# A decoder layer: V's bias folded into the projection's bias, V and the first parts of Q and K written by ScalarE

## The diff under test

V is copied from its bank to `VO` by ScalarE, one instruction for two row blocks, with no bias. A column of V's bias, repeated 128 times (`bvs`), is multiplied with the projection's weights once, and VectorE adds the product to the projection's bias `bps`. GpSimd adds `bps` to `x` only after that. In the batches (but not for batch 0 at the start) ScalarE writes the first part of queries and keys from the bank, right behind `qk`, and the bank is released by that. The broadcast load of V's bias is gone; V's bias comes with that of queries and keys.

```diff
...
-def decoder_layer(nc, x, ctx_n, ctx_t, wqk_t, bqk, wv_t, bv, wp_t, bp, wr_t, w1_t, w2_t, ws1_t,
+def decoder_layer(nc, x, ctx_n, ctx_t, wqk_t, bqkv, wv_t, wp_t, bp, wr_t, w1_t, w2_t, ws1_t,
                   ws2_t, ident_d, tri_d, const_d, table_d, meta_d, pads_d, out):
...
             wqk = sb1("wqk", [P, KD, 2 * D])
-            bqks = sb1("bqks", [P, 4])
+            bqks = sb1("bqks", [P, 6])
             wv = sb1("wv", [P, KD, D])
-            bvs = sb1("bvs", [P, D])
+            bvs = sb1("bvs", [P, KD, P])
             wp = sb1("wp", [P, KD, D])
...
         rstd_done = sem("rstd_done"); norm_done = sem("norm_done"); xb_done = sem("xb_done")
+        bvs_set = sem("bvs_set"); bias_mm = sem("bias_mm"); bias_done = sem("bias_done")
         tr_done = sem("tr_done"); xnT_done = sem("xnT_done")
...
             batch_load(0)
-            for dst, src in ((ident[:], ident_d), (wqk[:], wqk_t), (bqks[:], bqk)):
+            for dst, src in ((ident[:], ident_d), (wqk[:], wqk_t), (bqks[:], bqkv)):
                 sp.dma_start(dst, src).then_inc(w_first, 16)
...
                 (wv[:], wv_t),
-                (bvs[:], bv.partition_broadcast(P)), (bps[:], bp.partition_broadcast(P)),
+                (bps[:], bp.partition_broadcast(P)),
                 (tri_f[:], tri_d), (const[:], const_d),
...
                 mm.then_inc(qkmm_done, 1)
-                return qk_done, 4 * a + i + 1
+                if isinstance(a, int) and a == 0:
+                    return qk_done, i + 1
+                return q1_done, 4 * a + i + 1
...
                 mm.then_inc(vmm_done, 1)
-                return v_done, 4 * a + 2 * i + 2
+                return v_done, 2 * a + i + 1
+
+            def project_bias(prev):
+                pe.wait_ge(bvs_set, 1)
+                misc_free(prev)
+                for k in range(KD):
+                    mm = pe.matmul(end[:, 0:D], bvs[:, k, :], wp[:, k, :],
+                                   start=(k == 0), stop=(k == KD - 1))
+                mm.then_inc(bias_mm, 1)
+                return bias_done, 1
...
                 if s == 0:
-                    pe.wait_ge(v_done, 4 * (b + 1))
+                    pe.wait_ge(v_done, 2 * (b + 1))
                 if kb == 0 and not (isinstance(b, int) and b == 0 and s == 0):
...
                     in_end = turn_max(0, 0, in_end)
+            in_end = project_bias(in_end)
             last = in_mid, in_end
...
+            def first_part(a, i):
+                act.wait_ge(scr_out[i // 2], 32 * a)
+                c = CHUNKS[i]
+                act.activation(parts[:, 0, c, :], projected(a, i)[:], ACT.Identity,
+                               bias=bqks[:, c:c + 1]).then_inc(q1_done, 1)
+
+            def copy_v(a, par, i):
+                act.wait_ge(vmm_done, 2 * a + i + 1)
+                if i == 0 and not (isinstance(a, int) and a < 2):
+                    act.wait_ge(pv_done, SLOTS * (a - 1))
+                act.activation(
+                    VO[par][:, 2 * i:2 * i + 2, :, 1:1 + HD],
+                    value_place(a, i)[:].rearrange("p (t h d) -> p t h d", t=2, d=HD), ACT.Copy
+                ).then_inc(v_done, 1)
+
             def second_part(a, i):
...
                         copy_front(b - 2, 1, s - 2)
+                    if nxt and s in (5, 6):
+                        copy_v(b + 1, 1 - par, s - 5)
                     if nxt2 and s in (7, 8):
...
                         copy_qk(1, s)
+                        first_part(1, s)
                     if isinstance(b, int) and b == 0 and 2 <= s < 6:
...
                         copy_qk(b + 2, s - 9)
+                        first_part(b + 2, s - 9)
                     if nxt2 and 11 <= s < 15:
...
                     second_part(0, i - 1)
+            act.wait_ge(init, 4)
+            for i in range(2):
+                copy_v(0, 0, i)
             act.wait_ge(x_in[1], 16)
...
-            def first_part(a, i):
-                dve.wait_ge(qk_done, 4 * a + i + 1)
-                if not (isinstance(a, int) and a == 0):
-                    dve.wait_ge(scr_out[i // 2], 32 * a)
-                apart(dve)
+            def start_first(i):
+                dve.wait_ge(qk_done, i + 1)
                 dve.tensor_copy(parts[:, 0, CHUNKS[i], :], qk[:, i % 2, :]).then_inc(q1_done, 1)
...
                                   parts[:, 1, CHUNKS[i], :], ALU.subtract).then_inc(q3_done, 1)
-
-            def copy_v(a, par, i):
-                dve.wait_ge(vmm_done, 2 * a + i + 1)
-                if i == 0 and not (isinstance(a, int) and a < 2):
-                    dve.wait_ge(pv_done, SLOTS * (a - 1))
-                for t in range(2):
-                    dve.tensor_tensor(
-                        VO[par][:, 2 * i + t, :, 1:1 + HD],
-                        value_place(a, i)[:, t * D:(t + 1) * D].rearrange("p (h d) -> p h d", d=HD),
-                        bvs[:].rearrange("p (h d) -> p h d", d=HD), ALU.add
-                    ).then_inc(v_done, 1)
...
                     for q in ahead:
-                        if isinstance(b, int) and b == 0 and 1 <= s < 5 and q == 1:
-                            first_part(1, s - 1)
-                        if nxt2 and 10 <= s < 14 and q == 1:
-                            first_part(b + 2, s - 10)
-
                         for _ in range((0, 2, 1, 1)[q] if q >= start else 0):
...
                         finish(between)
-                    if nxt and s in (5, 6):
-                        copy_v(b + 1, 1 - par, s - 5)
                     if prv2 and s == 4:
...
             dve.memset(zeros[:], 0.0).then_inc(zeros_set, 1)
+            dve.wait_ge(w_first, 16 * 3)
+            dve.tensor_copy(bvs[:], bqks[:, 4:6].unsqueeze(2).to_broadcast([P, KD, P])
+                            ).then_inc(bvs_set, 1)
             for i in range(5):
                 if i < 4:
-                    first_part(0, i)
+                    start_first(i)
                     start_rest(i)
...
             norm_offset(1)
-            dve.wait_ge(w_in, 16 * 8)
-            dve.wait_ge(init, 4)
-            for i in range(2):
-                copy_v(0, 0, i)
+            dve.wait_ge(w_in, 16 * 7)
             dve.tensor_copy(tri[:], tri_f[:]).then_inc(tri_set, 1)
...
                     split_max(0, 0)
+            dve.wait_ge(bias_mm, 1)
+            dve.tensor_tensor(bps[:], end[:, 0:D], bps[:], ALU.add).then_inc(bias_done, 1)
             batch(0, 0)
...
             def first_rest(a, i):
+                pool.wait_ge(qk_done, 4 * a + i + 1)
                 pool.wait_ge(q1_done, 4 * a + i + 1)
...
             inverse_std(0)
-            pool.wait_ge(w_in, 16 * 8)
+            inverse_std(1)
+            pool.wait_ge(bias_done, 1)
             add_bias(0)
-            inverse_std(1)
             add_bias(1)
...
         "ctx_t": chunks(turned(ctx)),
-        "wqk_t": chunks(qkv_w[:2 * D].T), "bqk": qkv_b[:2 * D].reshape(4, P).T,
-        "wv_t": chunks(qkv_w[2 * D:].T), "bv": qkv_b[2 * D:],
+        "wqk_t": chunks(qkv_w[:2 * D].T), "bqkv": qkv_b.reshape(6, P).T,
+        "wv_t": chunks(qkv_w[2 * D:].T),
         "wp_t": chunks(proj_w.T), "bp": np.asarray(L0_attn_proj_b),
```

More of the change, by code:

```diff
@@ L826, in _ @@
                 used[i % 2] = project_qk(0, i, used[i % 2])
-            pe.wait_ge(w_in, 16 * 8)
+            pe.wait_ge(w_in, 16 * 7)
             for i in range(2):
```

## The program it belongs to

```python
def attention(x, qkv_w, qkv_b, proj_w, proj_b):          # D = 256, H = 16 heads of 16
    qkv = einsum('bsd,ed->bse', x, qkv_w) + qkv_b
    q, k, v = split into heads
    attn = softmax(einsum('bhqe,bhke->bhqk', q, k) / sqrt(16))
    out = einsum('bhqk,bhke->bhqe', attn, v)             # heads side by side again
    return einsum('bsd,ed->bse', out, proj_w) + proj_b

def context_attention(q, k, v):                          # 64 rows of context a batch
    return softmax(q @ k.T * 256 ** -0.5) @ v

def experts(x):                                          # 8 experts, the best 2 for each row
    p, e = top_k(softmax(x @ w_router.T), 2); p = p / sum(p)
    return relu(x @ ws1.T)**2 @ ws2.T + sum(p[i] * (relu(x @ w1[e[i]].T)**2 @ w2[e[i]].T))

x = x + attention(layernorm(x), qkv_w, qkv_b, proj_w, proj_b)
x = x + context_attention(layernorm(x), ctx, ctx)
x = x + experts(layernorm(x))                            # x: 8 x 512 x 256, float32
```

## The kernel as it stood

| | before |
|---|---|
| time, median of 3 | 947.94 us (944.91 to 949.83) |
| the profiled execution | 944.41 us, span 942.6 us |
| PE matmul busy | 854.0 us (91%) |
| DVE busy | 657.2 us (70%) |
| ACT busy | 591.8 us (63%) |
| POOL busy | 320.9 us (34%) |
| mean granted TensorE clock | 0.966 of full speed |

### One profiled run, no edit

The page is one execution under the profiler, slowest core; times in us unless marked ns, Lnnn a source line. Parts: engine busy times, 40 slices in busy tenths (PEclk is TensorE's granted clock), DMA queues, the critical chain, the costliest instruction groups (busy, mean ns, idle before and its releaser), DMA issues. The chain is left out here.

```text
span 942.6 us, 17677 instructions
## 1 busy us (share of the span) xinstructions
PE 854.0 (91%) x5232; PEld 514.9 (55%) x5232; DVE 657.2 (70%) x1551; ACT 591.8 (63%) x1259; POOL 320.9 (34%) x325
## 2 busy tenths in 40 slices
PE   4599999989999999999999999989966999999887
PEld 2223324435444443533543444436965999999887
DVE  4678687687878878777777787784673566664445
ACT  3236676666666667666666756887552677776544
POOL 1103211220264155126326303316365445554310
PEclk9679999999999999999999999999987899999989
DMA  3724942123135133314514513205322555453992
GB/s 115 175 53 119 206 108 69 51 85 75 48 119 97 37 96 104 78 51 131 89 42 133 121 47 133 77 13 147 128 80 68 152 155 140 142 142 109 262 249 92
DMA packets 103938, 102.15 MB, mean 108 GB/s; under 512 B 26646, under 2 KB 97558, under 8 KB 103574
## 3 DMA queue, kind: packets, MB, share of 16 engines
q1 hardware_dynamic: 91046, 78.93, 32.7%
q0 software_dynamic: 12800, 22.10, 8.4%
HBM read 59.68 MB, written 41.24 MB: 107 GB/s over the span
## 5 line engine op out<-in xcount | busy, mean ns | idle before, releaser
L1411 DVE TENSOR_REDUCE mneg<-bank 128x1 f32<-128x512 f32 x512 | 335.5, 682 | 110.3 <-PE bank L619 108.0
L1124 ACT ACTIVATE probs<-bank 128x512 f32<-128x512 f32 x512 | 284.1, 602 | 192.9 <-PE bank L674 191.3
L619 PE MATMUL bank<-KS,QS 96*128 96x512 bf16 x512 | 201.9, 396 | 25.8 <-DVE mneg L1411 15.4
L674 PE MATMUL bank<-QS,KS 98*128 98x512 bf16 x512 | 195.4, 384 | 2.0 <-ACT probs L1124 1.7
L687 PE MATMUL bank<-probs,VO 128*32 128x512 f32 x1024 | 136.4, 604 | 7.2 <-ACT o_sb L1070 6.7
L674 PEld LDWEIGHTS bank<-QS,KS 98*128 98x128 bf16 x512 | 50.5, 99 | 137.9 <-ACT probs L1124 74.6
L619 PEld LDWEIGHTS bank<-KS,QS 96*128 96x128 bf16 x512 | 50.1, 98 | 116.4 <-DVE mneg L1411 80.0
L2029 POOL DMA_INDIRECT y_rows<-yt,mt x72 | 69.0, 958 | 76.8 <-ACT yt L1307 76.5
L1962 POOL DMA_INDIRECT x_rows<-xn,rows_i x64 | 66.2, 1034 | 46.8 <-DVE rows_i L1619 28.7
L851 PE MATMUL bank<-ws,hs 128*128 128x256 f32 x384 | 56.4, 309 | 18.2 <-DVE hs L1724 16.9
L851 PE MATMUL bank<-w,xT 128*128 x432 | 71.7, 303 | 0.2 <-DVE xT L1865 0.2
(11 more groups left out here) (128 smaller groups left out, 1265.2 us busy)
## 6 DMA issues: line engine op xcount, KB each, us to landing
qk_parts<-parts SPq DMA_DIRECT2D x32, 384.0 KB, 2.5
QS<-qk_parts SPq DMA_DIRECT2D x192, 64.0 KB, 3.1
KS<-qk_parts SPq DMA_DIRECT2D x192, 64.0 KB, 3.2
xt<-x_rows SPq DMA_DIRECT2D x72, 128.0 KB, 2.1
xs<-in_x SPq DMA_DIRECT2D x8, 512.0 KB, 6.4
x_turned<-xrT SPq DMA_DIRECT2D x8, 512.0 KB, 4.5
w<-in_w_t SPq DMA_DIRECT2D x2, 2048.0 KB, 10.2
xs<-x_turned SPq DMA_DIRECT2D x16, 256.0 KB, 5.9
```

The lines of the kernel that those rows point to most:

```text
L619: pe.matmul(bank[4 + n % 2][:], QS[par][0:KS_ROWS, m, q * P:(q + 1) * P], KS[par][0:KS_ROWS, m, :], start=True, stop=True).then_inc(mx_rea ...
L674: pe.matmul(bank[n % NSB][:], KS[par][0:KM_ROWS, h, kb * P:(kb + 1) * P], QS[par][0:KM_ROWS, h, :], start=True, stop=True).then_inc(s_read ...
L1124: act.activation(probs[:, s % 2, j, :], bank[(GH * s + j) % NSB][:], ACT.Exp, scale=HD ** -0.5).then_inc(exp_done, 1)
L1411: dve.tensor_reduce(mneg[:, g % 2, m % GH * TB + q:m % GH * TB + q + 1], bank[4 + n % 2][:], AX.X, ALU.max, negate=True).then_inc(max_done, 1)
```

## On the chip

Change in run time: +0.76%.

| | before | after |
|---|---|---|
| time, median | 946.78 us (944.91 to 949.83, 5 runs) | 953.31 us (951.56 to 957.65, 5 runs) |
| ratio | | 1.0076, 95% interval 1.0053 to 1.0098 |
| the profiled execution | 944.41 us, span 942.6 us | 957.65 us, span 955.9 us |
| DVE busy | 657.2 us | 633.6 us |
| ACT busy | 591.8 us | 615.8 us |

The kernel became slower by three quarters of a per cent. The profiled execution after is the slowest of its five and has the lowest mean granted clock of them (0.959; the others 0.961 to 0.964). So the two traces lie 13.2 us apart where the medians lie 6.5 us apart, and some of what they differ by belongs to these two executions and not to the change.

What follows compares the result with a forecast made beforehand. The prediction took TensorE to bound the batches, so only its waits could change. From 947.9 us it took 4.5 us of saved waits, added 5 us of ScalarE delay and 1 us at the start: 949.4 us, range 939 to 959 us.

Steps and rivals of the forecast that it cites:

- the case called likeliest: Whole kernel: time stays within 0.5% of the kernel before, chance 0.40; faster by over 0.5% had 0.28.
- What bounds the slots: Steady batches: TensorE is the bound, waiting 10.0 us in 420 us for VectorE's maxima; only waits can change.
- The gain, forecast 4.5 us: Eight batches: a third of TensorE's 14 us of waits for VectorE's maxima is saved, 4.5 us.
- The step that failed: Query and key slots: new ScalarE work queues before the exponentials; a quarter of 2.7 us per batch is exposed.
- the 5 us forecast: Query and key slots: exposed ScalarE work costs 0.7 us in each of seven batches, or 5 us.
- The bias product, forecast 1 us: Start, before batch 0: one more addition on VectorE costs about 1 us with its wait.
- 947.9 - 4.5 + 5 + 1: Whole kernel, in us: starting time, less saved waits for maxima, plus exposed ScalarE work, plus the start's addition; gives 949.4.

## Review

### Why the time rose although the range held

The prediction was 949 us, no change, with 939 to 959 us as the range. Measured were 953.31 us and a ratio of 1.0076 to the kernel before. The time lies in the range; the case called likeliest, within half a per cent, did not come, and slower by over half a per cent (given 0.32) did.

The main cause: the first bfloat16 parts of queries and keys, made by ScalarE, lengthen slots 8 to 12 by 1.14 us in each of batches 1 to 5, 5.7 us in all. With V alone left on ScalarE and the first parts back on VectorE, the kernel took 944.75 us, ratio 0.9967 (0.9945 to 0.9990), and these slots 22.88 us as before. With the first parts alone on ScalarE it took 954.94 us, ratio 1.0071 (1.0045 to 1.0098), and these slots 24.03 us.

- **What bounds the slots.** The prediction took TensorE as the bound of the batches, held up by VectorE around V's projection and to be held up by ScalarE around those of queries and keys. Right. TensorE's wait for the maxima fell from 10.0 to 7.3 us in 420 us when V left VectorE, and stayed at 10.2 us when only the casts did. The Trainium skill, "Perfetto Trace Analysis", section "Optimizing Scalar/DVE Operations", says that offloading work to Scalar may make sense if DVE is saturated. This case agrees for V's slots (VectorE 4.93 of 5 us busy, 0.54 us gained in each of batches 2 to 5) and shows the other side in the slots where VectorE was busy for 2.85 of 5 us.
- **The gain, forecast 4.5 us.** With V alone moved, slots 4 to 8 of batches 0 to 6 got shorter by 3.4 us together (0.14, 0.12, four times 0.54 to 0.55, 0.99). Right in cause; three quarters of the size came. The changed kernel's trace shows 0.89 us in batch 0, but most of that is no gain of V: 0.68 us of it come with the first parts alone, which cost 0.90 us just ahead of these slots.
- **The step that failed: how ScalarE's new work reaches TensorE, and how much of it.** The prediction had it delay the exponentials, with three score tiles of slack, and took a quarter of 2.7 us a batch as exposed, 0.7 us in seven batches. The runs show another path. TensorE's wait for exponentials was 0.4 us in 420 us before and after. It waits for the projections' bank, which the first part holds, and for the copy of the attention output, which stands behind a first part on ScalarE. Of four first parts, each 0.57 us of ScalarE's time, two are exposed, 1.14 us in five batches, 5.7 us. That this is near the 5 us forecast is luck: the share was larger and the batches were fewer. One stands behind four norms and in front of the next projection's bank (TensorE waits 0.82 us, 0.24 before), one in slot 12 in front of the attention output's copy (1.41 us, 0.83 before). The other two fill time in which ScalarE waited for scores (0.61 and 0.78 us left of 1.19 and 1.36). With only these two left on ScalarE the slots took 22.89 us again and the kernel 944.94 us, ratio 0.9977 (0.9956 to 0.9998). With the bank handed back before the first part is made, 0.40 of the 1.14 us came back. With the output's copy put first in slot 12, 0.96 us came back in batch 1 but only 0.09 us in batches 3 to 5, where a VectorE instruction beside GpSimd's took 1.46 us in place of 0.61 and TensorE waited for the maxima behind it.
- **The bias product, forecast 1 us.** It cost 1.70 us, as its matmuls ran at half the granted clock (0.50) between the last maxima and the first exponential. Moved to TensorE's wait for the stacked keys it cost none of this, and took 1.10 us in place of 1.91.
- **What the sum left out: batch 0.** "947.9 - 4.5 + 5 + 1" has no term for it. With the measured sizes the three terms give -3.4 + 5.7 + 1.7, or 4.0 us more than before; the medians lie 6.5 us apart. In the traces slots 8 to 12 of batch 0 took 4.95 us more, and TensorE waits 2.87 us there for the row maxima. Their DMA is issued 3 us later (108.24 for 105.27 us), in part because VectorE had them later and in part behind the loads on SyncE's queue, and it lands after 8.5 us in place of 7.0. The wait is there in all six experiments too: 1.31 us with V alone, 1.59 us with the first parts alone, 1.44 us with V and half the first parts, 2.12 to 2.65 us where both halves are in full. But the one trace in which it is absent is an execution of 944.41 us, below all five times of its kernel, and the trace with 2.87 us is the slowest of five. So 4.95 us is probably more than the change costs in a usual execution, and how much of the wait is the change's was not isolated. The start varies too: the first score matmul came at 35.34 us in the trace before and at 35.0 to 36.5 us in the others, at 36.54 us with the start's code unchanged.

By the ratios, moving the first parts costs 1.09% (1.0076 less 0.9967) where V is moved too, some 10 us, and 0.71% (0.45 to 0.98) alone, some 7 us. 5.7 us of it are the five batches. Of the rest, the traces show 3.0 us in batch 0 (slots 4 to 12 take 43.60 us against 40.58 with V alone), with the doubt just named.

### What to carry to other kernels

Before work is moved to an engine with idle time, look at the slots where it will stand: an engine that is busy for 63% of the span had no gap at all in a window of 5 us in the middle of a batch, and four equal copies cost 0, 0.57, 0 and 0.57 us by what stood behind them. Ask for each moved instruction what the bound engine waits for next on that queue, a bank or a copy. Move those behind which the new engine itself waits for longer than they take, before the bound engine needs anything of it. A one-off product belongs in a wait that is there already.

### What the runs showed of the hardware

VectorE's cast of 128x512 float32 to bfloat16 took 0.40 to 0.43 us alone and 0.80 to 1.19 us when GpSimd was writing its own parts. Before the change, POOL and DVE in the timeline:

```profile
114.74 1.16 POOL L1944 TENSOR_TENSOR parts<-rest,parts 128x512 bf16<-128x512 f32 x1 [2.47 <-ACT parts L1062]
...
115.00 1.19 DVE L1376 CAST parts<-qk 128x512 bf16<-128x512 f32 x1
```

The cast ends 0.29 us after GpSimd's instruction. A VectorE instruction of 4 elements a partition took 0.17 us alone, 0.61 us beside the end of one GpSimd instruction and 1.46 us beside two in a row, and ended 0.03 us after GpSimd's. The Trainium skill, "Perfetto Trace Analysis", section "Optimizing Scalar/DVE Operations", says that GPSIMD and DVE share an SBUF read port, which an operation that uses both of DVE's ports holds to itself. The traces fit this: 1.19 us beside 0.43 and 1.46 us beside 0.17; which of the two engines held the port they don't show.

The granted clock, at 2.4 GHz in steady batches, fell in batch 0 in the three profiles in which TensorE had waited 2.65 to 2.87 us for the maxima's rows (0.84 to 0.95 from 110 to 120 us), and stayed at 1.00 in the four with 1.31 to 2.12 us. In the changed kernel a group of four projection matmuls took 2.76 us behind that wait and 1.88 us otherwise. There the clock was 0.50, its level of 1.2 GHz, from 119 to 122 us, after a wait of 2.87 us and 1.6 us of work at 1.00. So the wait was followed by further loss, a part of the 4.95 us by which slots 8 to 12 of batch 0 grew.

A first part written by ScalarE out of the bank took 688 ns and out of `qk` in SBUF 629 ns, the latter with no bias tile.
